# Group statistics: smaller last units, column sums by TensorE

**Trace summary.** One profiled execution on the slowest core, in us unless ns is written; L12 is line 12 of the kernel. 1 busy time (PEld: TensorE's weight loads), 2 busy tenths in 40 slices (PEclk: granted clock), 3 DMA queues, 4 the chain that ended last, 5 costly groups with the idle time before them and its releaser, 6 DMA issues.

```text
span 381.1 us, 10788 instructions; the slowest of 8 cores (378.9 to 381.1 us)
## 1 busy us (share of the span) xinstructions
PE 295.1 (77%) x4260; PEld 250.8 (66%) x4260; DVE 272.1 (71%) x523; ACT 205.9 (54%) x442; POOL 140.0 (37%) x104
## 2 busy tenths in 40 slices
PE   0076631111069998999999999999999999999985
PEld 0064431111058786988889888898898988889885
DVE  0196758565997589687686876878768677697784
ACT  0099999755986456273462643626436264361450
POOL 1000010000013997628357283572744728430002
PEclk9999985555557999999999999999999999999999
DMA  7999999999970310215043140331413404123004
GB/s 193 309 340 357 329 341 347 334 348 332 260 227 14 100 58 2 64 49 112 18 96 82 33 113 27 87 81 35 112 35 79 103 14 113 44 72 109 7 28 140
DMA packets 25298, 52.80 MB, mean 139 GB/s; under 512 B 1056, under 2 KB 22048, under 8 KB 24480
## 3 DMA queue, kind: packets, MB, share of 16 engines
q1 hardware_dynamic: 25248, 52.12, 45.3%
HBM read 43.72 MB, written 8.39 MB: 137 GB/s over the span
## 4 chain that ended last, share of the span: by engine, by line
PE 62%; DMA 12%; issue 11%; ACT 8%; DVE 5%; POOLq 1%; SPq 0%; DVEq 0%; ACTq 0%
PE ring L347 41%; PE ps_y L347 12%; PE ps_o L347 8%; DMA stat_ring<-in_x_rest 7%; DMA mine<-in_mine 4%; ACT ring L614 4%; ACT x_raw L598 2%; ACT q_apart L649 2%; PE ring L364 1%; DVE score L907 1%; DVE x_raw L954 1%; DVE peak L926 1%; POOLq L101 1%; DVE score L901 1%; ACT prob L661 0%
## 5 line engine op out<-in xcount | busy, mean ns | idle before, releaser
L347 PE MATMUL ring<-xT,w_hi 128*128 128x512 f32 x384 | 122.5, 403 | 3.1 <-ACT q_apart L649 1.9
L811 DVE BATCH_NORM_STATS2 lane_stat<-stat_ring 128x6 f32<-128x256 f32 (+1 forms) x236 | 70.8, 378 | 41.6 <-DMA stat_ring<-in_x_own 21.4
L347 PEld LDWEIGHTS ring<-xT,w_hi 128*128 128x128 f32 x384 | 70.0, 188 | 24.3 <-issue 8.2
L347 PE MATMUL ring<-xT,w_lo 128*128 128x512 f32 x192 | 74.9, 396 | 0.0
L768 POOL TENSOR_TENSOR xT<-x_centred,xT 128x1024 fp32r<-128x1024 f32 x15 | 36.0, 2397 | 82.8 <-ACT xT L624 82.1
L678 ACT ACTIVATE oT<-ps_o 128x1024 fp32r<-128x1024 f32 x15 | 15.4, 1029 | 83.2 <-PE ps_o L347 81.8
L764 POOL TENSOR_SCALAR x_centred<-x_raw,neg_mean 128x512 f32<-128x512 f32 x30 | 54.8, 1836 | 6.2 <-DVE xT L875 6.2
L755 POOL TENSOR_TENSOR x_raw<-x_raw,b_out 128x1024 f32<-128x1024 f32 x16 | 38.3, 2396 | 36.0 <-DVE probT L976 32.6
L614 ACT ACTIVATE ring<-stat_ring,minus_first 128x256 f32<-128x256 f32 (+1 forms) x104 | 44.9, 431 | 12.2 <-DMA stat_ring<-in_x_rest 12.0
L347 PE MATMUL ps_y<-wo_hi,oT 128*128 128x256 f32 x256 | 49.1, 283 | 0.9 <-DVE x_raw L954 0.9
L649 ACT ACTIVATE q_apart<-ring,bq 64x512 f32<-64x512 f32 x62 | 42.2, 681 | 4.0 <-PE ring L347 3.2
(11 more groups left out here) (79 smaller groups left out, 444.5 us busy)
## 6 DMA issues: line engine op xcount, KB each, us to landing
stat_ring<-in_x_rest SPq DMA_DIRECT2D x5, 4096.0 KB, 24.7
stat_ring<-in_x_own SPq DMA_DIRECT2D x2, 4096.0 KB, 22.5
x_raw<-in_x_own SPq DMA_DIRECT2D x16, 512.0 KB, 6.2
out<-x_raw SPq DMA_DIRECT2D x15, 512.0 KB
stat_ring<-in_x_rest SPq DMA_DIRECT2D x1, 2048.0 KB, 23.0
stat_ring<-in_x_rest SPq DMA_DIRECT2D x2, 1024.0 KB, 15.8
w_in<-in_w_in_t SPq DMA_DIRECT2D x1, 768.0 KB, 10.8
mask<-in_mask SPq DMA_DIRECT2D x1, 512.0 KB, 7.8
```

The lines of the kernel that those rows point to most:

```text
L347: return pe.matmul(o, l, r, start=start, stop=stop)
L811: last = dve.bn_stats(lane_stat[:, u, g].rearrange("p e s -> p (e s)"), slot(piece)[:, :, first:first + GS])
```

**Old kernel.**

| what | value |
|---|---|
| time, median of 3 (lowest to highest) | 382.61 us (382.28 to 384.14) |
| profiled execution: its own time, its span | 382.68 us, 381.1 us |
| busy share of the span: TensorE matmul, VectorE, ScalarE, GpSimd | 77%, 71%, 54%, 37% |
| stretch 60 to 90 us: TensorE busy, granted clock, DMA engines, GB/s | 4.38 us, 0.50, 99%, 339 |
| stretch 110 to 120 us: the same | 9.98 us, 0.57, 22%, 84 |
| stretch 30 to 60 us: the same | 15.83 us, 0.90, 102%, 343 |
| start to start of two ScalarE passes over a helped group of 32 tiles | 0.49 us |
| the last three small matmuls of the statistics on TensorE | 0.55, 0.60 and 0.64 us, from 113.28 to 115.07 us |
| last ScalarE pass over a helped group ends | 113.08 us |

**Task.**

```python
def _gn(v, G=32, eps=1e-5):            # group norm: mean and variance per image and group of 8 channels
    B_, H_, W_, C_ = v.shape
    g = v.reshape(B_, H_, W_, G, C_ // G)
    m = jnp.mean(g, axis=(1, 2, 4), keepdims=True)
    s = jnp.var(g, axis=(1, 2, 4), keepdims=True)
    return ((g - m) / jnp.sqrt(s + eps)).reshape(v.shape)

def _L0_conv_ref(x, w_in, b_in, w_out, b_out, band):
    H, D = 4, C // 4
    x2 = x.reshape(B * T, F, C)
    q, k, v = map(heads, jnp.split(x2 @ w_in.T + b_in, 3, axis=-1))
    scores = jnp.einsum('bhid,bhjd->bhij', q, k) / jnp.sqrt(D)
    scores = jnp.where(jnp.abs(i - j) <= band, scores, -jnp.inf)
    out = jnp.einsum('bhij,bhjd->bhid', jax.nn.softmax(scores, axis=-1), v)
    return out.transpose(0, 2, 1, 3).reshape(B * T, F, C) @ w_out.T + b_out

x = x + _L0_conv_ref(_gn(x), w_in, b_in, w_out, b_out, 16)
```

**Modification.** The last 64 tiles, not the last 32, come as smaller units: 16, 16, 16, 8 and 8 tiles, each with all 256 channels. In every unit that isn't the core's own, 5 of the 16 groups of each channel half are helped, where it was 8 of 32 groups in a large unit, 6 of 32 in one of 16 tiles and 3 of 16 in a half. ScalarE makes only the sums of squares of helped groups. Their plain sums are made by TensorE: a matmul over the raw tokens, two tiles (160 columns) at a time, gathers in one bank of PSUM, and VectorE reduces it at the end. The five dummy matmuls ahead of the small matmuls of the last units go, and the run at the end has 9 in place of 10.

```diff
-TAIL = (16, 16)
-HELP = {(32, 2): 8, (16, 2): 6, (16, 1): 3}
-WARM_END, WARM_BEFORE = 10, (3, 2, 0)
+TAIL = (16, 16, 16, 8, 8)
+HELP = 5
+TOKENS_AT_ONCE = 2
+WARM_END = 9
...
-    PIECES = [(u, range(KH)) for u in range(len(UNITS) - 1)]
-    PIECES += [(len(UNITS) - 1, range(k, k + 1)) for k in range(KH)]
-    OWN_PIECES, WHOLES = own_units, len(UNITS) - 1
+    WHOLES = own_units + rest_units
+    CUT = HG - HELP
...
+        def place(u):
+            before = sum(UNITS[:u]) // WHOLE
+            return before, sum(UNITS[:u]) % WHOLE
+        def slot(u):
+            n, start = place(u)
+            return stat_ring[:, n % SLOTS, C * start:C * (start + UNITS[u])].rearrange("p (j c) -> p j c", c=C)
...
+        SCRATCH = 2 * KH - 1
+        ps_cols = ring[:, SCRATCH, 0:TOKENS_AT_ONCE * KH * HELP * GS].rearrange(
+            "p (j k c) -> p j k c", j=TOKENS_AT_ONCE, k=KH)
...
+                before = place(u)[0] - SLOTS
                 if before >= 0:
                     sp.wait_ge(stat_taken, before + 1)
-                    if before < OWN_PIECES:
+                    if before < own_units:
                         sp.wait_ge(x_turned, KH * PAIRS_OF_UNIT * (before + 1))
                     else:
-                        sp.wait_ge(lane_summed, 2 * summed_before(before + 1))
-                sp.dma_start(landing(piece), source(piece)).then_inc(piece_in(piece)[0], 16)
+                        sp.wait_ge(lane_summed, summed_before(before + 1))
+                        sp.wait_ge(cols_read, before - own_units + 1)
+                sp.dma_start(landing(u), source(u)).then_inc(unit_in(u)[0], 16)
...
+            def meet_stats(u):
+                end = u == len(UNITS) - 1
+                taken, helped = slice(0, cut_of(u)), slice(CUT, HG)
+                if u >= own_units:
+                    pe.wait_ge(lane_summed, summed_before(u + 1))
+                    mm(halves(ps_sums[:, 1, :, 0], helped), share_one[:], halves(lane_sum[:, u - own_units], helped),
                        start=False, stop=False)
-                if piece >= len(PIECES) - len(WARM_BEFORE):
-                    pe.wait_ge(wo_high_made, 1)
-                    keep_warm(WARM_BEFORE[piece - len(PIECES)])
-                pe.wait_ge(stat_taken, piece + 1)
-                mm(ps_sums[:, 1, gs], share_one[:], lane_stat[:, u, gs, :, 2], start=False, stop=False)
+                pe.wait_ge(stat_taken, u + 1)
+                mm(halves(ps_sums[:, 1], taken), share_one[:], halves(lane_stat[:, u, :, :, 2], taken),
+                   start=False, stop=False)
                 if end:
                     pe.wait_ge(last_dev, 2)
                 else:
-                    pe.wait_ge(squares_made, piece + 1)
-                last = mm(ps_sums[:, :, gs], shares[UNITS[u]][:], lane_moved[:, :, u, gs], start=False, stop=end)
+                    pe.wait_ge(squares_made, u + 1)
+                last = mm(both(ps_sums, taken), shares[UNITS[u]][:], both(lane_moved[:, u], taken),
+                          start=False, stop=end)
                 if end:
                     last.then_inc(stats_met, 1)
+            def sum_columns(u):
+                pe.wait_ge(*unit_in(u))
+                if u == own_units:
+                    pe.wait_ge(x_kept, PAIRS * KH)
+                cols = slot(u).rearrange("p j (k c) -> p j k c", c=P)[:, :, :, GS * CUT:P]
+                for first in range(0, UNITS[u], TOKENS_AT_ONCE):
+                    n = min(TOKENS_AT_ONCE, UNITS[u] - first)
+                    last = mm(ps_cols[:, 0:n], share_one[:], cols[:, first:first + n],
+                              start=(u, first) == (own_units, 0),
+                              stop=u == len(UNITS) - 1 and first + n == UNITS[u])
+                last.then_inc(cols_read, 1)
...
-            for piece in range(len(PIECES)):
-                meet_stats(piece)
+            for u in range(own_units):
+                meet_stats(u)
+            sum_columns(own_units)
+            for u in range(own_units, len(UNITS)):
+                if u + 1 < len(UNITS):
+                    sum_columns(u + 1)
+                meet_stats(u)
+            pe.wait_ge(wo_high_made, 1)
             keep_warm(WARM_END)
             project_first()
...
-            def sum_stats(piece):
-                u, tiles = PIECES[piece]
-                _, helped = groups_of(piece)
-                act.wait_ge(*piece_in(piece))
-                for g in range(helped.start, helped.stop):
-                    first = GS * g - P * tiles.start
-                    for n, function in enumerate((ACT.Identity, ACT.Square)):
-                        done = 2 * (summed_before(piece) + g - helped.start) + n
-                        if done >= 2 * KH:
-                            act.wait_ge(lane_summed, done - 2 * KH + 1)
-                        act.activation(ring[:, done % (2 * KH), 0:UNITS[u] * GS].rearrange("p (j c) -> p j c", c=GS),
-                                       slot(piece)[:, :, first:first + GS], function, bias=minus_first[:, g:g + 1],
-                                       accum_out=lane_sum[:, n, u - own_units, g:g + 1]).then_inc(lane_summed, 1)
+            def sum_stats(u):
+                act.wait_ge(*unit_in(u))
+                for n in range(KH * HELP):
+                    g = n // HELP * HG + CUT + n % HELP
+                    done = summed_before(u) + n
+                    if done >= SCRATCH:
+                        act.wait_ge(lane_summed, done - SCRATCH + 1)
+                    act.activation(ring[:, done % SCRATCH, 0:UNITS[u] * GS].rearrange("p (j c) -> p j c", c=GS),
+                                   slot(u)[:, :, GS * g:GS * (g + 1)], ACT.Square, bias=minus_first[:, g:g + 1],
+                                   accum_out=lane_sum[:, u - own_units, g:g + 1]).then_inc(lane_summed, 1)
...
+                dve.wait_ge(cols_read, len(UNITS) - own_units)
+                for k in range(KH):
+                    last = dve.tensor_reduce(col_sum[:, k],
+                                             ps_cols[:, :, k].rearrange("p j (g c) -> p g j c", c=GS), AX_XY, ALU.add)
+                last.then_inc(cols_summed, 1)
+                dve.wait_ge(cols_summed, 1)
+                rest_share = sum(UNITS[own_units:]) * P * GS / COUNT
+                dve.scalar_tensor_tensor(out=col_part[:], in0=halves(first_mean[:], slice(CUT, HG)),
+                                         scalar=-rest_share, in1=col_sum[:], op0=ALU.mult, op1=ALU.add
+                                         ).then_inc(cols_summed, 1)
+                dve.wait_ge(cols_summed, 2)
+                dve.wait_ge(parts_cleared, 1)
+                dve.tensor_tensor(sum_parts[:, 0, :, CUT:HG, 2], col_part[:],
+                                  mine[:, CUT:HG].unsqueeze(1).broadcast_to([P, KH, HELP]), ALU.mult
+                                  ).then_inc(cols_summed, 1)
+                dve.wait_ge(cols_summed, 3)
                 dve.wait_ge(stats_met, 1)
                 for n in range(2):
                     last = dve.tensor_tensor(
-                        sum_parts[:, n], ps_sums[:, n].rearrange("p (k g) e -> p k g e", k=KH),
+                        sum_parts[:, n, :, :, 0:2], ps_sums[:, n].rearrange("p (k g) e -> p k g e", k=KH),
```

More of the change, by code:

```diff
@@ L73, in banded_attention @@
     UNITS = [WHOLE] * (own_units + rest_units) + list(TAIL)
[L74 removed]
+    assert sum(UNITS) * P == (OWN + REST) * SEQ and own_units <= SLOTS and sum(TAIL) == 2 * WHOLE
     COUNT = sum(UNITS) * P * GS
[L77 to L79 removed]
+    WHOLES = own_units + rest_units
+    CUT = HG - HELP
     PAIRS_OF_UNIT = WHOLE // TT
@@ L85, in banded_attention, with source @@
     out_pairs = out.rearrange("(n r) (t p) c -> p n (r t) c", p=P, r=TOGETHER)
-    def source(piece):
-        u, tiles = PIECES[piece]
-        cols = slice(P * tiles.start, P * tiles.stop)
+    def source(u):
         if u < own_units:
@@ L96, in source @@
         tokens = rest_flat[first:first + P * UNITS[u]]
-        if len(tiles) == KH:
-            return tokens.rearrange("(p j) c -> p (j c)", p=P)
-        return tokens.rearrange("(p j) c -> p j c", p=P)[:, :, cols]
+        return tokens.rearrange("(p j) c -> p (j c)", p=P)
     with ExitStack() as ctx:
@@ L201, in banded_attention @@
         stat_in = [sem(f"stat_in{i}") for i in range(SLOTS)]
-        half_in = [sem(f"half_in{i}") for i in range(len(PIECES) - WHOLES)]
+        small_in = [sem(f"small_in{i}") for i in range(len(TAIL))]
         stat_taken = sem("stat_taken")
         lane_summed = sem("lane_summed")
+        cols_read = sem("cols_read")
+        cols_summed = sem("cols_summed")
+        parts_cleared = sem("parts_cleared")
         consts_set = sem("consts_set")
@@ L268, in bank_set, with unit_in @@
             return slice(KH * n, KH * (n + 1))
[L270 to L274, removed]
+        def unit_in(u):
+            if u >= WHOLES:
+                return small_in[u - WHOLES], 16
```

(96 more changed lines are left out.)

49 lines of the change are left out of this document (16 added, 33 removed).

**After the run.** The kernel needs nearly the same time, 0.25% less.

The changed kernel takes 381.80 us (median of 22 runs), the kernel before 382.77 us (22 runs). The ratio is 0.9975, 95% interval 0.9968 to 0.9982: a gain of 0.95 us, a quarter of a per cent. It lies within half a per cent, but it is a gain. In some executions of any kernel here the cores of one die, or of both, run at a lower granted clock and the time is 4 to 8% longer: ratios and mean core spans leave these executions out, median times include them. The mean span of a core in the runs is 379.24 us. The profiled execution took 382.16 us, with a span of 380.6 us on the slowest core (core 4).

What follows compares the result with a forecast made beforehand. The prediction took DMA engines to pace the statistics, with VectorE and ScalarE binding their end. Terms of -1.2 (statistics), -0.5 (dummies) and +0.1 us (final reduce) gave -1.6 us, so 381.0 us, range 379.4 to 383.2.

Steps and rivals of the forecast that it cites:

- the DMA engines set the pace until the third unit of 16 has landed: Statistics stage: large units come 12.8 us apart, so the third unit of 16 tiles lands near 102.1 us.
- the work behind that landing: End of statistics: after 102.1 us VectorE ends at 111.8 us and ScalarE, the last engine, at 112.8 us.
- the column sums keep the clock high: TensorE in the statistics: column sums should hold the clock at its high level, so dummies no longer delay the projection.
- the high clock for the last small matmuls: End of statistics: three small matmuls take 1.2 us at the high clock, 1.8 us at the low one before.
- 0.5 us from dummies that no longer delay the projection: After the sums: dummies at the high clock save 0.5 us, since the low parts of the weights bind next.
- The term for the statistics: End of statistics: sums at 114.0 us, where they were taken at 115.18 us, 1.2 us saved.
- the longer final reduce: VectorE at the end of the statistics: the longer final reduce costs 0.1 us.
- The way to the slow side: Tail: clock stays low, a column matmul costs 0.6 us, TensorE ends near 117 us, giving 384 us; slower had chance 0.08.

**Why the time came out at 381.8 us, and where the prediction was right and wrong.**

The prediction was 381.0 us in a range of 379.4 to 383.2 us, by 1.6 us saved. The kernel takes 381.8 us, and 0.95 us were saved. It leaned to "within half a per cent", which held.

**The main cause** of the gain is that the statistics end sooner behind the same bytes of the image, because less work is left for the last 64 tiles. VectorE used to work 17.96 us without a gap from the landing of its last unit of 32 tiles. Now it has caught up when the third unit of 16 lands, 6.4 us later, and 12.16 us lead from there to the finished sums. In the mean of the cores the sums are read 18.56 us after tile 160 of the 192 others landed (18.51 us in a second run), where it was 19.48 us before. These 0.92 us are close to the measured 0.95 us, and that closeness is in part luck: in the profiled execution tile 160 landed 0.44 us later than before, and 0.41 us were gained in small amounts behind the sums. The attention only shifts: 42.75 us from the sums to the first store (42.88 before), 218.12 us from the first store to the last (218.21 before).

Neither half of the change was faster than before on its own. With the smaller units, but both sums still on ScalarE, the kernel took 384.49 us, 0.28% more than before, because the small units cost more per tile: the sums then came 14.52 us after the third unit of 16, where the changed kernel needs 12.16. With the column sums, but units of 32, 16 and 16, and 32 more TensorE instructions to shift the stream, the time was 384.16 us (ratio 1.0020; 1.0141 without those 32, with stops of TensorE in the attention), and a core gained 0.1 us in the mean (380.14 against 380.23 us). At the sums this kernel is almost as good as the changed one (18.7 us after tile 160), so that what the smaller units add there is 0.15 us; why it loses the rest behind them, with a late core in more than half of its runs, is not settled. That the gain was an effect of where the instructions lie is refuted: the kernel before, padded so that its attention starts at almost the same place in the instruction blocks, took 383.33 us, 0.17% more than before, and as long as before in the attention (218.18 us).

Step by step:

- **Right: the DMA engines set the pace until the third unit of 16 has landed.** VectorE, which had worked without a gap, now waits 3.24 us for that unit on the core profiled. It was put at 6.4 us behind tile 160; the mean is 6.40 us, but single cores show 5.4 to 7.6 us. On the core profiled it landed at 102.90 us, not 102.1, so that its sums were no earlier than before; in the mean of the cores it landed at 101.6 us.
- **Right: the work behind that landing.** VectorE was to need 9.7 us and needs 9.90 us; ScalarE 10.7 us and ends after 10.6 us, as the last engine. The estimates for 8 tiles, 0.125 us a group on VectorE and 0.34 us a pass on ScalarE, measure 0.127 and 0.33 us.
- **Half right: the column sums keep the clock high.** They lift the mean granted clock between 60 and 112 us from 0.50 to 0.80 to 0.84, but on seven of eight cores it fell once more at the wait for the third unit of 16. Core 4 waits 4.54 us for it, and its granted clock is 0.72 from 104 to 108 us and 1.00 from 108 to 112 us. That cost nothing on the path: TensorE is done with the column sums at 110.5 us, and ScalarE ends at 113.5 us.
- **Wrong: the high clock for the last small matmuls.** After the column sums TensorE waits for ScalarE. On six cores that wait was 2.24 us long, and on five of these the granted clock was 0.50, the 1.2 GHz level, for the matmuls behind it, which took 1.55 us; on the sixth, and on the other two, where the wait was 1.27 us, the clock stayed at 2.4 GHz and they took 0.88 us. Five of eight cores lost 0.7 us so, on the path. With the wait filled by two long dummies, and no instruction added, the sums came 0.3 us earlier and the kernel took 381.27 us, ratio 0.9957 to before in place of 0.9973; the two intervals just touch. "TensorE: Matmul & The Clock Gate" of the Trainium skill, in "What's actually happening", says that the throttled state is the default and activity lifts it; the rows agree, as the clock was lost in idle time and kept once that time was filled.
- **Wrong: 0.5 us from dummies that no longer delay the projection.** Of this term 0.12 us showed in the mean of the cores. The nine dummies take 2.29 us at the high clock and 4.19 us at the low one, and from the sums to the first store it is 42.7 to 42.8 us either way. Before, too, six of eight cores needed 42.67 us; only the two whose clock rose last, 5.4 us behind the sums, lost 0.65 and 1.0 us. Later waits take the difference up: between the sums and the first store TensorE waits 4.7 us in all on core 0, where the clock stayed high, and 2.7 us on core 4, where it fell. The start of the first projection was taken for the end of the path, and it is not.
- **The sum.** The term for the statistics was put at 1.2 us and is 0.92 us, short by less than the clock took (0.67 us on five of eight cores, 0.4 us in the mean); of the 0.5 us hardly anything is there; the longer final reduce costs 0.07 us (0.35 for 0.28 us), as said. Both misses made the forecast too fast, and the range was wide enough to hold them.

The way to the slow side, a low clock with TensorE falling behind, did not come about. The low clock was there, but for some microseconds only. A matmul of the column sums, two instructions, takes 0.44 us at the low clock (9 instructions from 104 to 106 us on core 4) and 0.28 us at the high one (8 from 107.44 to 108.56 us). The 0.6 us assumed for the low clock had no row behind it.

**What to carry to other kernels.**

Measure such a change from the landing of the same bytes to the last result, in the mean of the cores; one core's landing time moves by more than the gain, and even the mean over eight cores moved by 0.4 to 0.7 us between executions. When a helper engine hands over to TensorE at the end of a stage, look at how long TensorE idles ahead of the last matmuls, and fill that time with long instructions instead of many: two long dummies gave a ratio of 0.9957, six short ones that came on top 0.9983. And when only the number of TensorE instructions has changed and a distant stage is slower, look there for idle time put down to "issue" before the change itself is blamed.

**What the hardware showed that was not expected.**

- **Where the instruction stream is cut can cost a per cent.** With the column sums and units of 32, 16 and 16, the attention took 220.81 us from first to last store; 32 more TensorE instructions far ahead of it made that 218.48 us, and the ratio to the kernel before went from 1.0141 to 1.0020. What went were stops of up to 0.9 us in runs of small matmuls, 1.9 us in the mean of the cores and 3.7 us on the worst. "Runtime: NRT & Kernel Launch" of the Trainium skill, in "Instruction fetch mechanics", says that the sequencer fetches instructions in blocks of 16 KiB, or 256 instructions, through a DMA queue of its own, and that crossing into a new block is mostly hidden. The trace agrees on the queue and the size (35 instruction packets with 0.57 MB in the changed kernel, 16 KB each). If the stops are such crossings, their cost is not hidden here, where 2.3 us are lost. That they lie at the block borders is inferred from the padding, and no run shows which block came late.
- **One block more can cost at the program's end.** Six dummies (13 instructions more in all on the page, 36 packets for 35) lengthened the way from the last store issue to the end from 4.84 to 5.59 us, though the last matmul was 0.66 us earlier. With as many instructions as the changed kernel has it was 4.72 us. That the packet is the reason is inferred: one kernel shows it, and no row shows what the end waited for.
- **A VectorE TENSOR_TENSOR stood still while GpSimd ran one.** In the kernel with padded column sums one of 128x512 elements took 2.65 us, of which 2.10 us beside a TENSOR_TENSOR of GpSimd; beside a TENSOR_SCALAR of GpSimd, three microseconds earlier, it took 0.88 us. It is no single case. In the nine traces, of the kernel before too, 34 of these operations (prob times 1/total) overlap a TENSOR_TENSOR of GpSimd by over 1 us, and each takes the overlap and 0.55 us more; alone they take 0.69 us. Mostly nobody waits for them. On that one core TensorE did, idled 3.42 us, ran its next matmuls at a low clock, and the core was late by 3.9 us. Whether the other late cores of that kernel (over 2 us behind the median core in 6 of 11 runs) have the same reason stays open.
- **The same idle time cost one core its high clock and not another.** Behind an idle stretch of 2.24 us the last small matmuls ran at 0.53 to 0.50 on core 2 and at 1.00 on core 6 of the same execution; after that core 6, too, fell, to 0.66 in the microsecond that followed.
